# Three score banks, four maxima banks, and a new order of a round's work in an attention kernel

### What does this kernel compute?

```python
x = x + attn(layernorm(x))
x = x + ffn(layernorm(x))

# attn
q = q / sqrt(16)
score = einsum('bhqd,bhkd->bhqk', q, k) + einsum('bhqd,qkd->bhqk', q, pe_k)
attn = softmax(score)
ctx = einsum('bhqk,bhkd->bhqd', attn, v) + einsum('bhqk,qkd->bhqd', attn, pe_v)
return ctx @ W_out + b_out

# ffn
h = silu(fp4_linear(x, w_gate)) * fp4_linear(x, w_up)
return fp4_linear(h, w_down)
```

### What was edited?

It moves one PSUM bank from psS to psA and replaces the ORDER string. Both strings hold the same pieces: 64 M, 15 V, 4 N, 2 R, 4 X and one each of C, D, B, T, P, K and F.

```diff
 ORDER = (
-    "VMCMNMMDMNM", "MNMMRMNMM", "SMSBMSMSM", "SMSVMSMSMRM",
-    "SMVSMSVMSM", "SMSMSMSM", "SMVSMSXSM", "SMVSMSMSVM",
-    "SMSMSVSM", "SMSMSXSM", "SMVSMSVSMM", "SXMSMVSXSM",
-    "SMSMSSMM", "SVSMSMS", "SMVSMSTMSM", "SMPSMKSVMSMMVF",
+    "MRMMMNMMMMNMXMV", "NMMMMCN", "SMDMSMMSS", "MSVSSXSMM",
+    "MVSMSMMSVMSM", "SSMBSSMM", "SMSMVSMRMXMSM", "VSSSMVSMMM",
+    "MSSSPS", "MSSVSSMMM", "SVSSMSF", "SMXMSMMSS",
+    "VSMSSVS", "SMMMSVTMSS", "MKMSVMSSMMSVMM", "SSSMVSM",
 )
...
-SBANKS, ABANKS = 4, 3
+SBANKS, ABANKS = 3, 4
```

### What did one profiled run look like?

One profiled execution on the slowest core, in us unless ns is written; L12 is line 12 of the kernel. 1 busy time (PEld: TensorE's weight loads), 2 busy tenths in 40 slices (PEclk: granted clock), 3 DMA queues, 4 the chain that ended last, 5 costly groups with the idle time before them and its releaser, 6 DMA issues. The chain is left out here.

```text
span 2449.6 us, 51894 instructions
## 1 busy us (share of the span) xinstructions
PE 2264.2 (92%) x21220; PEld 1263.5 (52%) x21220; DVE 1895.6 (77%) x3489; ACT 1309.6 (53%) x2480; POOL 670.9 (27%) x430
## 2 busy tenths in 40 slices
PE   6989999999999999999999999999999999699998
PEld 3545555545555445445445444444544554476665
DVE  7786788778788878887687777777687772599997
ACT  2205666656566656665565665556565667233332
POOL 4002233222333323333232322223223322122111
PEclk9957898889899989997798888889798989799999
DMA  6833433333333333332333333233333332111100
GB/s 171 245 86 85 123 95 88 89 86 81 88 88 88 79 88 88 94 107 54 87 88 79 96 94 85 68 88 88 88 79 79 79 95 50 52 39 39 42 31 16
DMA packets 193567, 207.20 MB, mean 85 GB/s; under 512 B 14033, under 2 KB 176818, under 8 KB 191666
## 3 DMA queue, kind: packets, MB, share of 16 engines
q1 hardware_dynamic: 192178, 199.70, 32.2%
q0 software_dynamic: 1152, 4.19, 0.8%
HBM read 109.41 MB, written 93.34 MB: 83 GB/s over the span
## 5 line engine op out<-in xcount | busy, mean ns | idle before, releaser
L1195 DVE TENSOR_REDUCE amax<-psA 128x1 f32<-128x512 f32 x2048 | 1291.1, 683 | 401.1 <-PE psA L897 399.9
L1145 ACT ACTIVATE probs<-psS 128x512 f32<-128x512 f32 x1792 | 953.4, 604 | 572.7 <-PE psS L1003 569.4
L897 PE MATMUL psA<-keys,queries 48*128 48x512 f32 x2048 | 837.5, 508 | 68.2 <-DVE amax L1195 52.9
L1003 PE MATMUL psS<-queries,keys 52*128 52x512 f32 (+7 forms) x2176 | 652.8, 439 | 1.1 <-ACT probs L1145 1.0
L920 PE MATMUL psC<-probs,vals 128*32 128x512 f32 (+7 forms) x4352 | 550.4, 596 | 0.5 <-ACT probs L1145 0.5
L897 PEld LDWEIGHTS psA<-keys,queries 48*128 48x128 f32 x2048 | 361.9, 208 | 365.3 <-DVE amax L1195 296.6
L1003 PEld LDWEIGHTS psS<-queries,keys 52*128 52x128 f32 (+1 forms) x2176 | 334.3, 210 | 300.4 <-ACT probs L1145 199.9
L848 POOL TENSOR_TENSOR band_probs<-band_probs,side 128x2048 f32<-128x2048 f32 x64 | 290.2, 4555 | 309.5 <-PE psC L1015 309.5
L920 PEld LDWEIGHTS psC<-probs,vals 128*32 128x32 f32 (+1 forms) x4352 | 97.0, 108 | 187.4 <-issue 113.7
L1140 ACT ACTIVATE band_probs<-psS 128x512 f32<-128x512 f32 x256 | 138.9, 595 | 87.8 <-PE psS L994 86.1
L1541 PE MATMUL psG<-w_gate_up_T,f_xqT 128*128 128x352 f32 x512 | 162.7, 472 | 1.3 <-DVE f_silu L1709 0.8
(11 more groups left out here) (152 smaller groups left out, 1920.1 us busy)
## 6 DMA issues: line engine op xcount, KB each, us to landing
rel_skew<-rel_scores SPq DMA_DIRECT2D x32, 2048.0 KB, 6.9
rel_near<-rel_skew SPq DMA_DIRECT2D x128, 512.0 KB, 8.0
keys<-k_ring SPq DMA_DIRECT2D x48, 256.0 KB, 5.9
queries<-q_parts SPq DMA_DIRECT2D x192, 64.0 KB, 2.3
q_parts<-parts SPq DMA_DIRECT2D x16, 512.0 KB, 4.7
k_ring<-parts SPq DMA_DIRECT2D x12, 512.0 KB, 6.0
x_tok<-in_L_attn_x POOLq DMA_DIRECT2D x8, 512.0 KB, 5.7
ctx_d<-ctx_turned SPq DMA_DIRECT2D x64, 64.0 KB, 2.1
```

Of the source, the lines that this page charges most:

```text
L897: t.matmul(small("M", m, n), qs[r, qb, h // 2, u * P:(u + 1) * P], keys[r, par, h // 2, c0:c0 + NQ], start=True, stop=True).then_inc(small ...
L1003: ins = t.matmul(score("S", it, n, half)[:, o:o + k], keys[r, par, n % 2, c0:c0 + P], qs[r, qb, n % 2, q0:q0 + k], start=True, stop=True, ...
L1145: ins = a.activation(probs[:, probs_slot(it, n), half], src, ACT.Exp)
L1195: v.reduce_max(amax[:, place_of(h) * CH + u, k:k + 1], small("M", m, n), AX.X).then_inc(small_taken, 1)
```

### What were the times without the change?

| what | value |
|---|---|
| the three timed runs, median | 2437.48 us |
| profiled execution, its own time | 2451.27 us |
| span of that execution's trace | 2449.6 us |
| TensorE matmul busy | 2264.2 us, 92% |
| VectorE busy | 1895.6 us, 77% |
| ScalarE busy | 1309.6 us, 53% |
| GpSimd busy | 670.9 us, 27% |
| mean granted TensorE clock | 0.881 of full speed |
| one reduction of a maxima tile, VectorE (x2048) | 683 ns |
| one exponential of a far score tile, ScalarE (x1792) | 604 ns |

### Faster or slower?

Faster: a run takes 6.1% less time than it did.

The changed kernel takes 2285.74 us, the median of four runs (2273.72 to 2293.48), against 2436.68 us for the kernel before: a ratio of 0.9386, with a 95% interval of 0.9338 to 0.9435. The forecast was 2400 us with a range down to 2345.

A forecast was written before the change was run, and what follows sets the result against it. TensorE was taken to set the pace in the attention, matmuls busy 94%. 37 us of psA waits plus 10 to 15 us hidden under busy, less about 10 us of new score waits, gave net some 40 us: 2400 us, 2345 to 2465.

The forecast's parts named there:

- VectorE and TensorE run out of step, and a deeper queue cures it: Attention: VectorE idles 362.6 us for maxima products while TensorE waits for unread maxima banks; one more bank covers most losses.
- The visible waits for maxima banks: TensorE's maxima products finding all three psA banks unread: 48.9 us in 28 of 32 rounds, 56 us overall; 37 us go.
- waits counted as busy: Stretches where TensorE is paced by VectorE but counted as busy: may give some 10 to 15 us more gain.
- the order costs about 10 us of new score waits: New waits for score banks at runs SSS and at R followed by N, which takes three banks at once: about 10 us.
- The danger that was named: Three score banks tie TensorE to ScalarE's 604 ns at SSS; with maxima bursts, 2470 us; slower by over 1%: chance 0.20.
- The other half of that danger: Maxima come in bursts of up to ten, which four banks don't hold; part of the 1.5 us new waits per round.
- The mean clock stays: TensorE's granted clock, 0.92 and 0.83 in two stretches: mean put as unchanged, though a denser TensorE might be granted less.

### Why the forecast had the direction and missed the size

The main cause: before the change TensorE was held, over and over, at maxima banks that VectorE had not yet read, and most of that time stood in the profile as busy TensorE. Of 2048 maxima products 814 started within 150 ns of the release of their bank, in the changed kernel 237. With VectorE's reductions cut from 683 to 288 ns the old kernel fell from 2431.3 to 2303.8 us and the changed one stayed (2285.7 to 2283.9 us), so some 126 of the 146 us between them hang on the time that VectorE takes to read a bank.

- *VectorE and TensorE run out of step, and a deeper queue cures it.* Half right. VectorE's waits for maxima products fell from 362.6 to 223.7 us between 200 and 1900 us of the trace, with its work unchanged. But with the fourth maxima bank alone, in the old order, they were 346.1 us, and with the new order alone 272.6 us: the deeper queue needed the order.
- *The visible waits for maxima banks, 48.9 us, are 56 us for the whole kernel, and two thirds of them go; waits counted as busy add 10 to 15 us.* This is the step that failed. It took the matmul's own idle time for the wait. The weight loads, which wait for the bank ahead of the matmul, had 253.4 us of waits for VectorE in the same stretch, and 112.0 us after the change. The matmul's own waits, of which two thirds were to go, fell by 13 us only, to 35.9 us. Set beside the release of each bank, the loss was by an estimate 7.2 us per round before and 1.9 after, 170 us over 32 rounds, and the short reductions took 128 us off the old kernel, where the forecast had some 50. A row of TensorE's busy share could not have told: it was 92% before and 91% after, while the matmuls' busy time fell by 189 us for the same number of them. The Trainium skill says so in "Perfetto Trace Analysis", section "Identifying the Most-Contended Engine": the matmul busy share is not a good measure of how near TensorE is to its peak; this trace agrees.
- *The change moves a bank, and the order costs about 10 us of new score waits.* This failed too: the gain was put down to the bank, and the order counted as a cost. With the bank moved and the old order kept the kernel took 2498.3 us, 63 us slower than before; with the new order and the old banks 2352.7 us, 82 us faster; with both, 151 us faster. The bank is worth 67 us only under the new order, so the right direction was in part luck. The danger that was named, three score banks tying TensorE to ScalarE, showed in the old order: by the estimate 5.7 us per round at score banks against 1.4 before. The new order brought that to 1.1. The other half of that danger, maxima in bursts of up to ten, does not fit the string: ten stand in the first step, but the longest unbroken run is four. Nor does its sum come out: 1.5 us in each of 32 rounds are 48 us, about what the bank was to gain, which gives some 2437 us and not 2470.
- *The mean clock stays.* This held, as far as the scatter shows. In the two profiled executions it rose from 0.881 to 0.895; the clock has two levels, full and half, so the time at half clock fell from about 583 us ((1 - 0.881) x 2 x 2449.6) to about 480, and the products of the probabilities near the diagonal with the values went from a median of 421 ns to 273. But 0.881 is low for the kernel before: seven other executions had 0.886 to 0.902, the four of the changed kernel 0.895 to 0.904.
- *Not foreseen:* near pairs now wait 68 us for the gathered relative scores and the shift of the queries, probably because the second half of the relative products, which starts that chain, stands later in the round. No run moved it alone, and in the same order, with the halves of TensorE's rows exchanged in the maxima products, these waits were 28 us.

The page "TensorEngine Tiling (Array Packing)" of the Trainium skill, section "PSUM Bottleneck", warns that packing TensorE speeds up the products but not the emptying of PSUM. The trace agrees: two products on different halves of TensorE's rows can start within 3 ns of each other, and the reduction of one maxima tile takes 681 ns as it took 683 before. Exchanging the halves that the maxima products use, in the changed kernel, which nearly doubles the neighbours on the same half (17 to 32 of 96 per round), kept TensorE's matmuls busy for 94 us more and yet cost the kernel only 13 us, not the 110 us that this count had given beforehand: its idle time fell by 72 us and its granted clock was higher (0.913 to 0.927). What else held TensorE there is open. It was not VectorE's reductions: cut to 286 ns, they moved the changed kernel by 2 us only.

What stays open besides is how the 82 us of the order alone divide. Grouping far scores and maxima products in pairs at their old places and with the old banks, different halves side by side, was worth 35 us; the rest lies in where the long pieces and the bursts stand, which no run took apart.

### What carries over to other kernels?

When TensorE feeds several readers through a few PSUM banks, read the waits at the weight loads and the readers' idle time, not TensorE's idle time alone: a held product can hide behind the one ahead of it. Their sum is not the time lost, though: with the new order and the old banks the weight loads of the maxima waited 275.7 us, against 253.4 before, and the kernel was 82 us faster. The split of banks and the order of work are one choice; test each alone, since the split that wins with one order (67 us) can lose with another (63 us). To find out what a queue costs, make its reader fast, leaving all else, and see whether the variants meet.

### What did the runs show of the hardware?

A stall can cost TensorE more than its own length. Windows of the changed kernel around two such waits (start:end length, then busy us of PE, PEld, DVE, ACT, POOL, then granted clock), and its matmuls in the second and third of them, with a line from 952.84 us, at full clock, ahead:

```profile
985.00:994.00 9.00, 9.00 (x70) 3.13 (x63) 8.86 (x18) 7.63 (x17) 0.00 (x0) 1.00 1.01 202
994.00:1001.00 7.00, 3.24 (x36) 2.57 (x36) 3.08 (x5) 1.65 (x3) 0.72 (x2) 0.72 0.24 46
1001.00:1007.00 6.00, 6.00 (x55) 3.37 (x54) 4.37 (x7) 2.17 (x4) 0.00 (x0) 0.50 0.20 66
1007.00:1020.00 13.00, 12.74 (x188) 8.93 (x186) 11.55 (x21) 9.58 (x19) 6.73 (x4) 0.99 0.01 2
```

```profile
952.84 0.71 PE L985 MATMUL psS<-ident,rel_near 64*128 64x64 f32 x16
...
997.08 1.12 PE L985 MATMUL psS<-ident,rel_near 64*128 64x64 f32 x16 [1.82 <-POOL rel_near L818]
1000.13 1.11 PE L994 MATMUL psS<-queries,keys 50*128 50x128 f32 x8 [1.93 <-DMA queries<-shift]
1001.05 1.16 PE L897 MATMUL psA<-keys,queries 48*128 48x512 f32 x4
1002.03 1.12 PE L985 MATMUL psS<-ident,rel_near 64*128 64x64 f32 x16
```

TensorE was busy and at full clock, then idle for 1.82 and 1.93 us, and in the six busy microseconds behind that it was granted half: 1.2 GHz in place of 2.4. Sixteen products of a near pair took 1.12 us here and 0.71 us at full clock; four maxima products took 1.16 us here and 1.04 us in the burst at 953.84 us. Of all 43 idle pieces of over 1.5 us between 200 and 1900 us in this trace, the median granted clock of the six microseconds behind was 0.52, and of the six ahead 1.00. The Trainium skill, "TensorE: Matmul & The Clock Gate", section "A second HAM failure mode: psum-queue depth-cycling", tells of a kernel whose cycling through PSUM banks made TensorE idle in short pieces and the clock swing between its two levels. The trace of the kernel before fits that in part: it has some 583 us at the half clock in all, and between 200 and 1900 us only six idle pieces of over 1.5 us. But from kernel to kernel the clock did not follow the bank waits: with the new order and the old banks, where the weight loads of the maxima waited as long as before, it was 0.883 to 0.906, and the changed kernel had 0.895 to 0.904. No run here changed the clock alone, so its own share of the 151 us is not shown.
